# Score pieces of group 0 ahead of the last rope, and two small steps later in the loop

## The diff under test

Tile 4's queries of group 0 (job q4) go from the parts in SBUF straight to the query stack, six DMAs on the SP queue; the load from DRAM stays for the other groups. Group 0's pieces on the second query tile come ahead of group 1's first four. Sixteen pieces instead of 18 stand ahead of the first SHIFT, and two instead of three between it and the first X. The buffers of the last two jobs change places, since q4's buffer is read longer. The last group's SHIFT is held back to the step before the first TURN, and the first LESS comes two steps after its TURN instead of one.

```diff
--- before.py
+++ after.py
@@ -108,7 +108,7 @@
 
 def buffer_of(job):
 
-    return 2 if job == len(JOBS) - 1 else job % 2
+    return {len(JOBS) - 2: 2, len(JOBS) - 1: 0}.get(job, job % 2)
 
 
 def parts_written(job):
@@ -119,8 +119,8 @@
 
 
 def attention_plan():
-    ahead = [("S", u, n) for u in range(2) for n in range(HG)] + [("S", 0, n) for n in range(HG, len(PIECES) - 1)]
-    ahead += [("S", 1, HG), ("S", 0, len(PIECES) - 1), ("S", 1, HG + 1), ("SHIFT", 0)]
+    ahead = [("S", 0, n) for n in range(SECOND)]
+    ahead += [("S", 1, 0), ("S", 1, 1), ("S", 0, 8), ("S", 0, 9), ("S", 0, 10), ("S", 1, 2), ("S", 0, 11), ("S", 1, 3), ("SHIFT", 0)]
 
 
     queue = [("S", u, n) for u in range(GROUPS) for n in range(len(PIECES)) if ("S", u, n) not in ahead]
@@ -145,14 +145,15 @@
         if kb == LAG and u:
             plan.append(("OUT", u - 1))
 
-        while given < min(len(queue), rate * (x + 1)) and x >= (queue[given][1] - FIRST + 1) * T + 2:
+        while given < min(len(queue), rate * (x + 1)) and x >= (queue[given][1] - FIRST + 1) * T + 2 \
+                and (queue[given] != ("SHIFT", GROUPS - 1) or x >= PROJECT_AT[0] - 1):
             plan.append(queue[given])
             given += 1
         for i in range(NQT):
             if x == PROJECT_AT[i]:
                 assert given == len(queue)
                 plan.append(("TURN", i))
-            elif x == PROJECT_AT[i] + 1:
+            elif x == PROJECT_AT[i] + NQT - i:
                 plan.append(("LESS", i))
     return plan + [("PROJ", 0, 1 + 3 * DONE_C + n) for n in range(3)] + [("HALF", 1)]
 
@@ -161,7 +162,7 @@
 
 PROJECT_AT = ((GROUPS - 2) * T + 5, (GROUPS - 2) * T + 9)
 DONE_C = CH - 1
-EARLY, START = HG + len(PIECES) + 3, 3
+EARLY, START = HG + len(PIECES) + 1, 2
 PLAN = attention_plan()
 S_EVENTS = [e for e in PLAN if e[0] in ("S", "SHIFT", "OUT", "HALF", "TURN")]
 S_AT = {e: n for n, e in enumerate(S_EVENTS)}
@@ -177,7 +178,7 @@
 
 WO_AT = GROUPS - FIRST + 1
 SPREADS = ((0, len(JOBS) - 3, 4), (0, len(JOBS) - 1, 4), (1, len(JOBS) - 2, 6), (1, len(JOBS) - 1, 7))
-EARLY_AT = (0, 2 * HG, EARLY - 1 - 2 * HG)
+EARLY_AT = (0, SECOND, EARLY - 1 - SECOND)
 
 def build(nc, x_d, wq0_d, w0r_d, biases_d, wff_d, lb0_d, wq_d, wk_d, wv_d, wo_d, w1m_d, lb1_d,
           cos_d, sin_d, mask_d, out_d):
@@ -366,6 +367,13 @@
                     eng.dma_start(k_stk[0][b * HD:(b + 1) * HD, :, JOBS[n][0] * P:(JOBS[n][0] + 1) * P],
                                   part[buffer_of(n)][0:GF, 0, place(n, k), :]).then_inc(done, 16)
 
+        def last_queries(eng, n, done):
+
+            for k, blocks in enumerate(((0, 3, 5), (1, 4), (2,))):
+                eng.wait_ge(S[("hi_r", "mid_r", "low_r")[k]], n + 1)
+                for b in blocks:
+                    eng.dma_start(q_stk[0][b * HD:(b + 1) * HD, :, P:QS], part[buffer_of(n)][0:GF, 0, place(n, k), :]).then_inc(done, 16)
+
         def written(eng, *jobs):
             for n in jobs:
                 eng.wait_ge(parts_out[buffer_of(n)], parts_written(n))
@@ -418,7 +426,9 @@
                 load_keys(sp, u, 0, SEQ, first_in[u % NSTK])
 
             for n in range(len(JOBS)):
-                if n == JOBS.index((5, "k")):
+                if n == JOBS.index((4, "q")):
+                    last_queries(sp, n, tile1_in[0])
+                elif n == JOBS.index((5, "k")):
                     written(sp, JOBS.index((4, "k")))
                     load_keys(sp, 0, HALF, 5 * P, second_in[0])
                 elif n == len(JOBS) - 1:
@@ -556,8 +566,7 @@
             rstd_of(T - 1, 2)
             q4, k5, k6 = range(len(JOBS) - 4, len(JOBS) - 1)
             written(pool, q4)
-            for u in range(2):
-                load_queries(g, u, P, QS, tile1_in[u])
+            load_queries(g, 1, P, QS, tile1_in[1])
             last_keys(g, k6, k6_in)
             pool.wait_ge(S["p2_full"], T)
             for n in range(1, NSTK):
@@ -776,7 +785,7 @@
                 if n == 0:
                     pe.wait_ge(first_in[u % NSTK], (u // NSTK + 1) * 16 * 2 * NPARTS)
                 elif u < FIRST and n == HG:
-                    pe.wait_ge(tile1_in[u], 16 * NPARTS)
+                    pe.wait_ge(tile1_in[u], 16 * (NPARTS if u else NT))
                 elif u < FIRST and n == SECOND:
                     pe.wait_ge(second_in[u], 16 * NPARTS)
                     if u == 0:
@@ -956,15 +965,14 @@
                     spread_keys(m, k)
 
             project_v(T - 1, {1: lambda: sub_job(k6, 1), 2: piece, 3: lambda: spread_all(0), 5: piece, 7: lambda: turn_job(k7), 9: piece})
-            piece()
             sub_job(k7, 0)
             spread_keys(1, 0)
-            piece()
+            early_pieces(2)
             sub_job(k7, 1)
             spread_keys(1, 1)
             piece()
             spread_keys(1, 2)
-            early_pieces(3)
+            piece()
             spread_all(2)
             piece()
             spread_all(3)
@@ -1056,6 +1064,9 @@
                 act.wait_ge(S[("kt_full", "hi_sub", "mid_sub")[k]], n + 1)
                 if k == 0 and buffer_of(n) == 2:
                     act.wait_ge(S["att_r"], 2 * T)
+                elif k == 0 and n == len(JOBS) - 1:
+                    act.wait_ge(parts_out[0], parts_written(JOBS.index((4, "q"))))
+                    act.wait_ge(tile1_in[0], 16 * NT)
                 elif k == 0 and n >= 2:
                     act.wait_ge(parts_out[buffer_of(n)], parts_written(n - 2))
                 bank = b_tr2 if n == len(JOBS) - 1 else b_kt
```

## The computation

```python
xn = layernorm(x)
x = x + attn0(xn) + ffn0(xn)      # attn0: per token, over its own 16 x 16 dims; ffn0: W, gate, LoRA ranks
xn = layernorm(x)
# attn1: 32 heads of 16, rope on q and k, causal
q, k, v = (proj(w) for w in (wq, wk, wv))
q, k = rope(q), rope(k)
scores = where(causal, q @ k.T / 4, -inf)
out = softmax(scores) @ v
x = x + out @ wo.T + ffn1(xn)     # ffn1: top 2 of 4 LoRA experts
```

## The kernel as it stood

| What | Value |
|---|---|
| Median of 3 runs | 254.71 us (254.5 to 255.32) |
| Profiled execution | 255.1 us, span of its slowest core 253.4 us |
| TensorE busy | 229.5 us, 91% |
| VectorE busy | 201.1 us, 79% |
| ScalarE busy | 131.9 us, 52% |
| GpSimd busy | 121.4 us, 48% |
| Score pieces, full width (L800) | 88 at 384 ns |
| Maxima with mask (L1547) / without (L1549) | 56 at 688 ns / 32 at 684 ns |
| Exponentials (L1222) | 64 at 709 ns |

### Its profile

How to read it: one execution, slowest core, us unless ns; L and a number is a source line. 1 busy time by engine, 2 the same in 40 slices (tenths; PEclk the granted TensorE clock), 3 DMA queues, 4 the chain that set the end, 5 groups by cost and what they waited for, 6 DMA issues and landing times.

```text
span 253.4 us, 4949 instructions; the slowest of 8 cores (252.3 to 253.4 us)
## 1 busy us (share of the span) xinstructions
PE 229.5 (91%) x1713; PEld 156.7 (62%) x1713; DVE 201.1 (79%) x487; ACT 131.9 (52%) x246; POOL 121.4 (48%) x135
## 2 busy tenths in 40 slices
PE   4588697899989999999988999999999999999993
PEld 1355465578767777878856666666556566556651
DVE  2585789899999998978989978799899999883112
ACT  3475773753734728262162562565565566776220
POOL 4707692786496978997831159312112111155100
PEclk9999997999999999999999999999999999999996
DMA  6998009720022200203305457766866364000002
GB/s 120 296 256 279 6 18 246 175 62 0 3 62 63 48 14 6 58 0 73 70 17 119 104 96 140 132 100 134 160 127 118 72 128 162 9 3 3 0 3 83
DMA packets 31063, 22.60 MB, mean 89 GB/s; under 512 B 22164, under 2 KB 25524, under 8 KB 30646
## 3 DMA queue, kind: packets, MB, share of 16 engines
q1 hardware_dynamic: 30334, 21.72, 36.5%
q0 software_dynamic: 704, 0.56, 1.7%
HBM read 17.62 MB, written 4.46 MB: 87 GB/s over the span
## 4 chain that ended last, share of the span: by engine, by line
PE 65%; DVE 17%; issue 5%; POOL 5%; DMA 3%; ACT 3%; SPq 1%; POOLq 0%; DVEq 0%; ACTq 0%
PE ps L598 23%; PE ps L866 8%; PE ps L800 8%; PE ps L842 7%; PE ps L604 3%; DMA raw<-in_w0r 3%; POOL prod_qk L503 3%; PE ps L610 3%; DVE ps L1326 3%; PE ps L927 2%; DVE ps L1308 2%; PE ps L848 1%; PE ps L691 1%; PE ps L724 1%; POOL prod_av L514 1%
## 5 line engine op out<-in xcount | busy, mean ns | idle before, releaser
L1222 ACT ACTIVATE probs<-ps 128x1024 f32<-128x1024 f32 (+3 forms) x64 | 43.8, 709 | 30.3 <-PE ps L842 18.0
L576 POOL TENSOR_SCALAR_AFFINE_SELECT probs<-probs 128x512 f32<-128x512 f32 x16 | 10.2, 637 | 64.3 <-ACT probs L1222 64.3
L503 POOL TENSOR_TENSOR prod_qk<-qkv 128x1024 f32<-128x1024 f32 x16 | 37.9, 2381 | 4.4 <-DVE ps L1326 3.2
L1547 DVE CUSTOM_DVE_ANT_0 masked<-ps,stair 128x512 bf16<-128x512 f32 x56 | 36.9, 688 | 3.8 <-PE ps L800 3.3
L514 POOL TENSOR_TENSOR prod_av<-pe,qkv 128x1024 f32<-128x1024 f32 x15 | 35.5, 2387 | 6.9 <-ACT pe L1101 6.9
L800 PE MATMUL ps<-k_stk,q_stk 96*128 96x512 bf16 x88 | 30.2, 384 | 0.5 <-DVE pmx L1547 0.2
L842 PE MATMUL ps<-q_stk,k_stk 98*128 98x256 bf16 (+5 forms) x256 | 30.2, 232 | 0.0
L842 PEld LDWEIGHTS ps<-q_stk,k_stk 98*128 98x128 bf16 x256 | 20.1, 98 | 10.4 <-issue 1.4
L479 POOL TENSOR_TENSOR rstd<-vare,neg_half 128x1 f32<-128x1 f32 x16 | 8.8, 551 | 36.2 <-DVE vare L1272 33.8
L866 PE MATMUL ps<-probs,vpad 128*32 128x256 f32 (+5 forms) x512 | 24.3, 306 | 0.0
L1062 ACT CAST part<-ps 128x512 bf16<-128x512 f32 x30 | 17.5, 585 | 10.8 <-PE ps L610 6.7
(11 more groups left out here) (210 smaller groups left out, 532.7 us busy)
## 6 DMA issues: line engine op xcount, KB each, us to landing
kparts<-part SPq DMA_DIRECT2D x16, 192.0 KB, 3.4
xs<-in_x SPq DMA_DIRECT2D x8, 256.0 KB, 6.8
k_stk<-kparts SPq DMA_DIRECT2D x4, 384.0 KB, 5.2
k_stk<-kparts SPq DMA_DIRECT2D x10, 128.0 KB, 4.7
k_stk<-kparts SPq DMA_DIRECT2D x6, 192.0 KB, 4.4
raws<-in_wq SPq DMA_DIRECT2D x4, 256.0 KB, 5.3
raws<-in_wff SPq DMA_DIRECT2D x4, 256.0 KB, 8.8
raws<-in_wk SPq DMA_DIRECT2D x1, 1024.0 KB, 8.5
```

What stands on the lines that cost most here:

```text
L503: g.tensor_tensor(prod_qk[:, d:d + h], q[:, d:d + h].unsqueeze(2).broadcast_to([P, h, HD, HKV]), k.unsqueeze(1).broadcast_to([P, h, HD, HK ...
L1222: sc.activation(probs[:, n % P_RING, :, q0:QS], src, ACT.Exp, scale=SM_SCALE).then_inc(S["x_read"], 1)
L1547: v.tensor_tensor_reduce(masked[:, k % 2, :], src, stair[:, :], 1.0, -3.0e38, ALU.add, ALU.max, col).then_inc(S["s_read"], 1)
```

## Timing with the edit

Run time went up by 2.4%.

The change makes the kernel slower: 261.05 us median of 6 executions (259.76 to 261.36) against 254.68 us, a ratio of 1.0238 (95% interval 1.0213 to 1.0262). The profiled execution took 261.07 us, with a span of 259.2 us on its slowest core.

What follows compares the result with a forecast made beforehand. Bound: TensorE in program order around the hand-over and at the loop's end; TensorE and VectorE both nearly full in the main loop. Head and loop unchanged, tail saving 0.8 to 1.0 us: 254.71 less 0.8, 253.9 us, range 252.9 to 255.1.

Steps and rivals of the forecast that it cites:

- The direct load lands in time: Before the loop: second query tile, cast by 143.5 us, lands after 2.6 to 5.2 us, before group 0 needs it near 148.9.
- First exponentials at about the same time: At the hand-over: three pieces fewer ahead, about 0.9 us of TensorE, but the stack copy uncovered; start about unchanged.
- Head and loop together to change by nothing, give or take 0.8 us: Hand-over and main loop: no net change, within 0.8 us, with the first exponentials at about the same time.
- The term for the three pieces, 0.9 us: Three pieces leave the stretch before the first exponentials and return in the loop, about 0.9 us of TensorE.
- The way to the other side, 255.6 us by a full VectorE: Loop: three maxima find VectorE full, TensorE pays 1.9 us less the tail's 1.0; slower by over 0.3% had chance 0.17.
- Two waits fewer at the end of the loop, 0.8 to 1.0 us: Loop's end: TensorE waits of 0.45 and 0.60 us go, each covered by a score block, saving 0.8 to 1.0 us.

## Review

### Why the prediction was wrong

The forecast was 253.9 us, faster; measured were 261.05 us, slower by 2.4%. The main cause has two parts, both made by the new order of pieces at the hand-over from the last key job to the attention loop (the stretch from the first score block to the first transposition of the projection). Three score pieces of group 1 moved from ahead of the loop into it, so the maxima of groups 1 and 2 end later, and TensorE waits 1.19 and 1.39 us, on every core, for their SHIFTs (the small product of 0.22 us that turns a group's maxima into rows of its query stack). And TensorE has nothing left to do while the last keys are copied to the stack: it waits 0.67 us on every core, and behind that wait its clock falls to half (a granted clock of 0.50, 1.2 GHz) on some cores. On the three cores where it fell in the profiled execution this costs 2.7 us (1.1 to 1.25 us up to the first score block, 1.5 to 1.6 us in the loop), and on the same three cores the clock falls once more behind the wait of 1.39 us, for another 1.5 us. With a product of 0.8 us moved into the wait for the stack copy and the loop's pieces three places earlier for these two groups alone, everything else of the change kept, no clock fell there, the two long waits went, and the kernel took 254.30 us against 254.93 us (ratio 0.9977, 0.9960 to 0.9994).

- **The direct load lands in time: right.** The forecast was that group 0's second query tile, sent from SBUF, would land before its first use near 148.9 us. The six DMAs were issued from 140.35 to 144.04 us on core 7 and landed after 1.8 us at the median, less than the 2.6 to 5.2 us that the forecast allowed; the first piece that reads the tile runs at 148.07 us, and TensorE is busy without a break from 148 to 158 us there.
- **First exponentials at about the same time: right at full clock, wrong on the cores that count.** From the turn of the last key job to the first score block it is 9.70 us instead of 9.60, as forecast; on cores 0, 4 and 6 it is 10.8 to 10.95 us. The prediction saw that the stack copy would have no work of TensorE behind it and gave that no price of its own. At full clock three pieces fewer balance it: with the wait covered this stretch took 9.18 us, 0.4 us less than before. They do not balance the fall of the clock, which the prediction nowhere considers.
- **"Head and loop together to change by nothing, give or take 0.8 us": this is the step that failed.** Head (from the turn of the last key job to the first score block) and loop together took 75.4 us instead of 72.0 on a core at full clock, and 79.6 us on the slowest. The loop took 65.67 us instead of 62.35 on a core at full clock. The term for the three pieces, 0.9 us, was right: TensorE is busy for 62.16 us in the loop instead of 61.25. But with the first exponentials at the same time nothing was left to balance it, so the two statements of the forecast do not add up to nothing. The missing term is 1.19 + 1.39 = 2.6 us for the SHIFTs (net of all other waits TensorE's idle time in the loop grew by 2.4 us). The prediction treated pieces as work that may run anywhere in the loop, and did not ask how many of them a group still needs before its SHIFT. Before, two score blocks and two weighted sums stood between group 1's last piece and its SHIFT; afterwards one score block. With the stack copy's wait covered and these two SHIFTs one piece further back, the kernel still took 257.65 us; shorter waits, the last for the DMA of the shift's rows, took the place of the long ones. The second missing term is the clock, 4.2 us on the three cores where it fell.
- **The way to the other side, 255.6 us by a full VectorE: a wrong mechanism.** VectorE's busy time in the loop did grow, from 56.75 to 58.01 us, by 1.26 us instead of the 1.9 us forecast. But with the same three maxima in the loop, only early enough, the loop took 63.2 us instead of 65.7.
- **Two waits fewer at the end of the loop, 0.8 to 1.0 us: right.** The waits of 0.45 and 0.60 us, for the last group's SHIFT and for the first output's high part, are gone. These two edits alone, on the kernel before, gave 253.99 us against 255.04 us, a ratio of 0.9961 (0.9942 to 0.9980).

That the wait at the stack copy is what lets the clock fall there rests on counts: in the two kernels that have it, the change itself and the one with all pieces three places earlier, the clock fell behind it on 8 of 16 profiled cores; with one product of 0.8 us moved into it, on none of 32 in four kernels. Why it falls on some cores and not on others is not shown, nor what in the wait matters: from 159 to 165 us TensorE is still idle for 0.76 us with the cover, against 0.99 us without it on a core whose clock stayed full, only in other places.

### What to carry to other kernels

When work moves from one stage into the next, ask which of it a later chain still needs, and count the work that stands between its last producer and its first consumer in program order; the total load of an engine does not show it. If a small operation in the order waits, moving it back helps only if the chain behind it has room; else its inputs must come earlier. And look at every core, with its clock: a wait that looks too short to matter can cost several times its length behind it (here 0.67 us cost another 2.7 us), on some cores only, and the slowest core sets the time.

### What the runs showed of the hardware

- A wait of 0.67 us on TensorE, in a window of 3 us that was 2.23 us busy, was followed by half clock on half of the 16 profiled cores that met it (0.61, 0.50 and 0.75 granted in the three windows of 3 us behind it on core 0, then 1.00 again); the same program kept the full clock on the others. In the loop, the clock fell behind the wait of 1.39 us on three cores of the change, the same three on which it had fallen before, and with the wait at the stack copy covered on one core of eight. It fell on none of these 16 cores behind the wait of 1.19 us, some 10 us earlier. The Trainium skill's page "TensorE: Matmul & The Clock Gate", section "A second HAM failure mode: psum-queue depth-cycling", tells of a kernel in which short idle times between groups of matmuls make the clock alternate between half and full. The trace agrees in this: windows that lie wholly in one state show 1.00 or 0.50, and the clock fell behind idle times of 0.67 and 1.39 us.
- The last step of group 1's shift took 0.62 us on VectorE at 171.46 us, where the same operation took 0.17 us before. A select of GpSimd ran at 171.43 us for 0.63 us beside it. At group 2 it is the first step, 0.52 us instead of 0.17, again beside a select. This is so on all eight cores of the change, and on all of the two other kernels with these late SHIFTs; with the pieces three places earlier both steps took 0.17 us on all cores, with no select beside them. So some 0.8 us of the 2.6 us of waits may be owed to this neighbour. Whether the one slows the other was not tried.
